# Causal attention with 75 used rows, half-sized first chunks, and scores for the exponentials placed ahead of scores for the maxima

**Profile.** How to read it: one execution, slowest core, us unless ns; L and a number is a source line. 1 busy time by engine, 2 the same in 40 slices (tenths; PEclk the granted TensorE clock), 3 DMA queues, 4 the chain that set the end, 5 groups by cost and what they waited for, 6 DMA issues and landing times. The chain is left out here.

```text
span 937.2 us, 14556 instructions; the slowest of 8 cores (925.0 to 937.2 us)
## 1 busy us (share of the span) xinstructions
PE 710.6 (76%) x5084; PEld 406.8 (43%) x5084; DVE 602.3 (64%) x1227; ACT 429.1 (46%) x854; POOL 417.2 (45%) x358
## 2 busy tenths in 40 slices
PE   3388687777679999869887898766566666888776
PEld 1011355454333343336665577542223333575465
DVE  4499534634499894277746585448899957747523
ACT  4544123323236667447643575436433414644542
POOL 3297202203011231379803785121699729814821
PEclk9689989987899999999989899989598898999888
DMA  5872000005611000011100011001466311100110
GB/s 151 259 199 67 11 1 23 12 1 125 153 53 53 2 2 2 25 41 37 36 13 13 12 36 37 1 17 48 159 202 211 102 54 23 36 13 12 24 24 12
DMA packets 19246, 53.85 MB, mean 57 GB/s; under 512 B 4223, under 2 KB 7231, under 8 KB 18223
## 3 DMA queue, kind: packets, MB, share of 16 engines
q1 hardware_dynamic: 19175, 52.94, 19.9%
HBM read 44.00 MB, written 1.64 MB: 49 GB/s over the span
## 5 line engine op out<-in xcount | busy, mean ns | idle before, releaser
L1731 DVE TENSOR_REDUCE causal_peak_parts<-psum 128x1 f32<-128x512 f32 (+3 forms) x152 | 91.0, 653 | 18.8 <-PE psum L1559 15.0
L1676 ACT ACTIVATE arena<-psum 128x512 f32<-128x512 f32 (+1 forms) x152 | 76.3, 583 | 40.2 <-PE psum L1594 40.0
L2497 POOL TENSOR_TENSOR arena<-arena,w_minus_half 128x16 f32<-128x16 f32 x27 | 78.6, 2910 | 34.2 <-DVE arena L2350 34.2
L1499 POOL TENSOR_SCALAR_AFFINE_SELECT arena<-arena 128x128 f32<-128x128 f32 (+2 forms) x88 | 30.2, 345 | 121.0 <-ACT arena L1676 117.5
L987 POOL TENSOR_TENSOR arena<-arena 128x1024 f32<-128x1024 f32 (+1 forms) x32 | 73.9, 2335 | 20.4 <-POOLq L680 13.8
L2240 ACT ACTIVATE arena<-psum,arena 128x128 f32<-128x128 f32 x208 | 56.6, 383 | 56.4 <-DVE arena L2366 56.4
L1986 PE MATMUL psum<-weights_layers,arena 128*128 128x512 f32 x108 | 59.1, 674 | 17.4 <-DVE arena L2339 10.1
L1556 PE MATMUL psum<-arena 128*128 128x512 bf16 (+3 forms) x192 | 57.9, 347 | 10.6 <-DMA causal_mask<-in_c_causal 6.2
L982 ACT ACTIVATE psum<-arena,weights_later 128x1024 f32<-128x1024 f32 x32 | 35.7, 1118 | 54.2 <-DVE arena L1016 52.3
L2492 POOL TENSOR_TENSOR arena<-arena 128x1024 f32<-128x1024 f32 x23 | 54.1, 2354 | 7.6 <-DVE arena L2339 7.6
L3255 PE MATMUL psum<-w_identb 128*128 128x512 bf16 x162 | 44.6, 429 | 12.5 <-PEq L581 3.8
(11 more groups left out here) (367 smaller groups left out, 1744.0 us busy)
## 6 DMA issues: line engine op xcount, KB each, us to landing
arena<-scan_rows_large SPq DMA_DIRECT2D x32, 512.0 KB, 4.4
arena<-scan_rows_small SPq DMA_DIRECT2D x32, 256.0 KB, 4.3
arena<-arena SPq DMA_DIRECT2D x54, 130.0 KB, 2.4
arena<-in_c_pads SPq DMA_DIRECT2D x4, 896.0 KB
weights_layers<-in_pack_layers SPq DMA_DIRECT2D x1, 3378.0 KB, 20.8
weights_later<-in_pack_later SPq DMA_DIRECT2D x1, 2094.5 KB, 12.3
arena<-causal_parts_q SPq DMA_DIRECT2D x9, 192.0 KB
arena<-causal_parts_k SPq DMA_DIRECT2D x9, 192.0 KB
```

Of the source, the lines that this page charges most:

```text
L1676: act.activation(probs_of(t)[:, heads[0]:heads[0] + len(heads), lo - half * BANK:hi - half * BANK], place, ACT.Exp, scale=SCALE).then_inc( ...
L1731: dve.tensor_reduce(part[:, heads[0]:heads[0] + len(heads), qt, part_of:part_of + 1].rearrange("p h a -> p (h a)"), place[:, 0:len(heads) ...
L2497: pool.tensor_tensor(RN[:, s4, :], SS[:, s4, :], k.minus_half[:, 0:2 * HEADS], ALU.pow).then_inc(rn_in.sem, 1)
```

**Timings so far.**

| | us |
|---|---|
| median of three executions | 940.28 |
| the profiled execution | 938.91 |
| its span, slowest core | 937.2 |
| TensorE busy | 710.6 |
| VectorE busy | 602.3 |
| ScalarE busy | 429.1 |
| maxima of this stage (VectorE, line 1731, 152 steps) | 91.0 |
| exponentials of this stage (ScalarE, line 1676, 152 steps) | 76.3 |

**Reference program.**

```python
def heads(W):
    return (x @ W).reshape(B, S, 16, 8).transpose(0, 2, 1, 3)
Q, K, V = heads(WQ), heads(WK), heads(WV)          # x is layer-normed, S = 1024
score = jnp.einsum('bhqd,bhkd->bhqk', Q, K) / sqrt(8)
score = score + mask                               # -inf above the diagonal
score = score - jnp.max(score, axis=-1, keepdims=True)
score = jnp.exp(score)
score = score / jnp.sum(score, axis=-1, keepdims=True)
out = jnp.einsum('bhqk,bhkd->bhqd', score, V)
return out.transpose(0, 2, 1, 3).reshape(B, S, E) @ WO
```

**Modification.** Chunks are taken as three first halves, then three second halves, and the last group as before, second half first. Where two steps could start at the same time in the ordering model, the exponentials' scores now come first and the maxima's last, and the model's costs of a maximum and an exponential are smaller. Contraction uses 75 rows, the maxima stand right behind the 72, and the constant has 3 rows in place of 56. Picks on TensorE make only the first half of group 0; its second half, and each half of the other groups, has its own store to DRAM, load and semaphore. The first split of the maxima reads PSUM directly. The values with their column of ones have two buffers and are filled for each chunk, not for each group.

```diff
-    CHUNKS = [(0, 0), (0, 1), (1, 0), (1, 1), (2, 0), (2, 1), (3, 1), (3, 0)]
+    CHUNKS = [(0, 0), (1, 0), (2, 0), (0, 1), (1, 1), (2, 1), (3, 1), (3, 0)]
...
-                options.append((max(pe, ready), 1, "ring"))
+                options.append((max(pe, ready), 3, "ring"))
...
-                    options.append((max(pe, ready, peaks[c]), 3, "second"))
+                    options.append((max(pe, ready, peaks[c]), 1, "second"))
...
-                act = max(act, pe + 0.25, value_end[tile - 4] + 0.2 if tile >= 4 else 0.0) + 0.2 + cols * 0.00084
-                act_end.append(act)
+                act = max(act, pe + 0.25, value_end[tile - 4] + 0.2 if tile >= 4 else 0.0) + 0.05 + cols * 0.00084
+                act_end.append(act + 0.12)
...
-                    cost = 0.15 + cols * 0.00104 if step[0] == "score" else 1.5
+                    cost = 0.08 + cols * 0.00104 if step[0] == "score" else 1.5
...
-                ring_end.append(dve)
+                ring_end.append(dve + 0.08)
...
-    PEAK = 96
+    PEAK = ROWS
+    USED = ROWS + PARTS
...
-            sp.dma_start(QK[ROWS:P, s, :, :], k.dram["c_pads"]).then_inc(cleared.sem, 16)
+            sp.dma_start(QK[ROWS:USED, s, :, :], k.dram["c_pads"]).then_inc(cleared.sem, 16)
...
-        PICKS = [(c, m, h) for c in range(HALVES) for m in range(2) for h in range(IN)]
+        PICKS = [(m, h) for m in range(2) for h in range(IN)]
...
+                for half in range(HALVES):
+                    for count in (first, second, third):
+                        sp.wait_ge(count.sem, count.at(2 * half + 2))
+                    if half == 0:
+                        for g in range(1, GROUPS):
+                            keep(g, 0)
+                        load_half(sp, 1, 0)
+                load_half(sp, 2, 0)
+                for g in range(GROUPS):
+                    keep(g, 1)
                 maxima(0)
-                load_round(sp, 2)
+                load_half(sp, 0, 1)
                 maxima(1)
-                load_round(sp, 3)
-                for g in range(2, len(CHUNKS)):
+                load_half(sp, 3, 0)
+                load_half(sp, 1, 1)
+                maxima(2)
+                load_half(sp, 2, 1)
+                load_half(sp, 3, 1)
+                for g in range(3, len(CHUNKS)):
                     maxima(g)
...
-    pads = np.zeros((P - 72, 2, 4 * SEQ), dtype=np.float32)
-    pads[24:27, 1] = 1.0
+    pads = np.zeros((3, 2, 4 * SEQ), dtype=np.float32)
+    pads[:, 1] = 1.0
```

More of the change, by code:

```diff
@@ L1348, in causal_attention @@
     V = k.arena6[:, 0:TOK].rearrange("p (r j c) -> p r j c", r=GROUPS, j=TPB)
-    VS = k.zpart(0).rearrange("p j (h e) -> p j h e", h=IN)
+    VS = [k.zpart(0).rearrange("p j (h e) -> p j h e", h=IN), k.arena6[:, TOK + 3 * P + 3 * SEQ:][:, 0:TOK].rearrange("p (j h e) -> p j h e", h=IN, e=STRIP)]
     scratch = k.arena6[:, TOK + 3 * P + SEQ:]
@@ L1361, in clear_first, with columns @@
         for s in range(SLOTS):
-            sp.dma_start(QK[ROWS:P, s, :, :], k.dram["c_pads"]).then_inc(cleared.sem, 16)
+            sp.dma_start(QK[ROWS:USED, s, :, :], k.dram["c_pads"]).then_inc(cleared.sem, 16)
     layernorm(k, turn=(FT, 0), sp_first=clear_first)
-    kept_q = nc.dram_tensor("causal_parts_q", (GROUPS, HALVES, PARTS, IN * HD, BANK), BF16).ap()
-    kept_k = nc.dram_tensor("causal_parts_k", (GROUPS, PARTS, IN * HD, SEQ), BF16).ap()
-    def q_columns(h, t, count=IN * BANK):
+    kept = nc.dram_tensor("causal_parts_kept", (GROUPS, HALVES, 2, PARTS, IN * HD, BANK), BF16).ap()
+    def columns(h, t, count=IN * BANK):
         first = t // BANK * IN * BANK + h * BANK + t % BANK
@@ L1377, in causal_attention @@
      peak, split, inverse, ready) = [k.count("causal_" + n) for n in names]
-    written = [k.count(f"causal_written{g}") for g in range(GROUPS)]
-    loaded = [k.count(f"causal_loaded{s}") for s in range(SLOTS)]
+    written = [[k.count(f"causal_written{g}_{half}") for half in range(HALVES)] for g in range(GROUPS)]
+    loaded = [[k.count(f"causal_loaded{g}_{half}") for half in range(HALVES)] for g in range(GROUPS)]
+    LOADS = 16 * (1 + PARTS)
     peaks_in = k.count("causal_peaks_in")
@@ L1391, in causal_attention, with load_half @@
         inv = sb("inverses", [P, HALVES, PER_HALF, IN])
-        low = sb("low", [IN * PER_HALF, 2, P])
+        low = sb("low", [IN * PER_HALF, P])
         lowb = sb("low_parts", [IN * PER_HALF, PARTS, P], BF16)
-        def load_round(sp, r):
-            sp.wait_ge(written[r].sem, written[r].at(48))
-            for a in range(PARTS):
[L1399 to L1403, removed]
+        def load_half(sp, r, half):
+            sp.wait_ge(written[r][half].sem, written[r][half].at(16))
+            cols = columns(0, half * BANK)
+            of_q = kept[r, half, 0].rearrange("c (e h) t -> (c e) (h t)", e=HD)
+            sp.dma_start(QK[0:ROWS, r, 0, cols], of_q.unsqueeze(0).broadcast_to([PARTS, PARTS * HD, IN * BANK])).then_inc(loaded[r][half].sem, 16)
+            for a in range(PARTS):
+                of_part = kept[r, half, 1, a].rearrange("(e h) t -> e (h t)", e=HD)
+                sp.dma_start(QK[a * PARTS * HD:(a + 1) * PARTS * HD, r, 1, cols],
+                             of_part.unsqueeze(0).broadcast_to([PARTS, HD, IN * BANK])).then_inc(loaded[r][half].sem, 16)
         CH = [(c, m) for c in range(TOK // BANK) for m in range(2)]
-        PICKS = [(c, m, h) for c in range(HALVES) for m in range(2) for h in range(IN)]
+        PICKS = [(m, h) for m in range(2) for h in range(IN)]
         def by_act(n):
-            return PICKS[n][0] == 1 or PICKS[n][2] % 2 == 0
+            return PICKS[n][1] % 2 == 0
         def wait_picked(eng, n):
@@ L1419, in picked_place @@
         def picked_place(n):
[L1420 to L1423, removed]
+            m, h = PICKS[n]
+            return QK[0:ROWS, 0, m, columns(h, 0, BANK)]
         CLEARED = SLOTS + 1
@@ L1443, in _ @@
                 sp.dma_start(mask[:, :], k.dram["c_causal"]).then_inc(cleared.sem, 16)
-                for count in (first, second, third):
-                    sp.wait_ge(count.sem, count.at(len(CH)))
                 def maxima(g):
                     r, half = CHUNKS[g]
-                    sp.wait_ge(split.sem, split.at(4 * g + 4))
                     for a in range(PARTS):
-                        into = QK[PEAK + a:PEAK + a + 1, r, 0, q_columns(0, half * BANK)].rearrange("a (p c) -> a p c", p=IN * PER_HALF)
+                        sp.wait_ge(split.sem, split.at(PARTS * g + a + 1))
@@ L1453, in maxima, with keep @@
+                        into = QK[PEAK + a:PEAK + a + 1, r, 0, columns(0, half * BANK)].rearrange("a (p c) -> a p c", p=IN * PER_HALF)
                         sp.dma_start(into, lowb[:, a, :]).then_inc(peaks_in.sem, 16)
-                def keep(g):
+                def keep(g, half):
                     rows = slice(g * IN * HD, (g + 1) * IN * HD)
-                    for half in range(HALVES):
-                        sp.dma_start(kept_q[g, half].rearrange("a q t -> q a t"), parts[rows, 0, :, half * BANK:(half + 1) * BANK]).then_inc(written[g].sem, 16)
-                    sp.dma_start(kept_k[g].rearrange("a q t -> q a t"), parts[rows, 1]).then_inc(written[g].sem, 16)
@@ L1461, in _ @@
[L1461 to L1464, removed]
+                    sp.dma_start(kept[g, half].rearrange("m a q t -> q (m a) t"),
+                                 parts[rows, :, :, half * BANK:(half + 1) * BANK].rearrange("q m a t -> q (m a) t")).then_inc(written[g][half].sem, 16)
+                for half in range(HALVES):
[5 more added lines that the diff above has]
+                        load_half(sp, 1, 0)
@@ L1477, in _ @@
                 cp.then_inc(ready.sem, 1)
-                pool.memset(VS, 0.0).then_inc(ready.sem, 1)
-                pool.wait_ge(ready.sem, ready.at(2))
-                pool.memset(VS[:, :, :, HD:HD + 1], 1.0).then_inc(ready.sem, 1)
+                for vs in VS:
+                    pool.memset(vs, 0.0).then_inc(ready.sem, 1)
                 pool.memset(part[:, :, :, :], MASKED).then_inc(ready.sem, 1)
@@ L1485, in _, with values @@
                     pool.tensor_tensor(parts[:, m, 2, of_c], REST[:, i % 2, :], parts[:, m, 1, of_c], ALU.subtract).then_inc(third.sem, 1)
[L1487 to L1491, removed]
+                def values(c):
+                    r, half = CHUNKS[c]
+                    used = (half + 1) * PER_HALF
+                    if c >= 2:
+                        pool.wait_ge(pv.sem, pv.at(order.last_tile[c - 2] + 1))
+                    pool.wait_ge(v_in.sem, v_in.at(half + 1))
+                    pool.tensor_copy(VS[c % 2][:, 0:used, :, 0:HD], V[:, r:r + 1, 0:used, :].rearrange("p r j (h e) -> p (r j) h e", h=IN)).then_inc(vs_in.sem, 1)
                 def cap_probs(j):
@@ L1499, in cap_probs @@
                     pool.affine_select(place, place, [[0, len(heads)], [1, P]], ALU.is_ge, 0.0, base=0, channel_multiplier=-1).then_inc(capped.sem, 1)
```

(58 more changed lines are left out.)

**Effect.** Run time went up by 4.2%.

The changed kernel takes 978.83 us (median of four, 977.89 to 980.59) against 940.1 us: a ratio of 1.042, interval 1.0395 to 1.0445. The profiled execution took 977.89 us, with a span of 976.2 us on its slowest core, core 5. Nearly all of the loss lies in the causal stage. Measured from the start of the first maximum to the start of the last exponential, the stage's length was 141.5 us before (median of the eight cores, 140.7 to 142.8) and is 183.4 us now (180.1 to 183.6), 41.9 us more; it begins 4.7 us earlier (first maximum at 239.8 us as a median over the cores, 244.5 before).

The account below looks back on a forecast made before the run. The causal stage was taken as bound by the mask wait, then a full TensorE, then ScalarE's leftover exponentials; 5 us from the fill, 1 from picks, 11 from the tail made 17, giving 923 us, 911 to 938 in 8 of 10 cases.

Parts of the forecast that it names:

- the tail: End of the causal stage: exponentials left behind the last maximum, about 30 us, could shrink to 17; 11 us taken as saved.
- TensorE's 120 us of score work: Middle of the causal stage: TensorE already full, 40 us hold about 100 of 304 score steps, so all want about 120 us.
- The other side: Causal stage: maxima starve, both engines alternate, stage grows about 5 us, to 945 us; slower by over 2% had chance 0.06.
- half-loads that come late: Causal stage: half-loads reaching the second chunk a little late cost some of the saving; no separate size given.
- The smaller fill: Head of the causal stage: small fills take away most of TensorE's 6.24 us wait for the mask; 5 us saved.
- the fewer picks: Before the first maxima: 24 pick matmuls (7.9 us) leave TensorE, having held maxima back perhaps 2 us; 1 us saved.
- Two rows: Causal stage readings: ScalarE's first exponential waits until 262.73 [rows 1]; VectorE has nothing left after 361 [rows 2, 3].

**Why the prediction was wrong.**

It forecast 923 us, 17 us saved, and the kernel lost 38.7 us, nearly all in the causal stage (from its first maximum to its last exponential, 183.4 us in place of 141.5).

**The main cause is the order of the scores.** The step that failed is that scores for the exponentials ahead of those for the maxima would fill ScalarE sooner and shrink the tail, with the middle held by TensorE's 120 us of score work in whatever order. With the new priorities and costs of the ordering model alone put into the kernel before, the stage grew from 141.5 to 166.2 us and VectorE's wait for scores from 14.7 to 41.8 us at nearly the same clock; with the order alone taken back out of the changed kernel the stage fell from 183.4 to 157.4 us, while the clock of 300 to 340 us rose from 0.69 to 0.87. TensorE takes its steps strictly in the order laid down. The old priority gives short alternating runs; the new one, as the ordering model lays it, gives this in the kernel before with only the order new, around one second-half chunk of each (r a step of VectorE's ring, nearly always scores for a maximum; s scores for an exponential; v values):

```
old  rsrsrssrssrrsrsvrssrsrvrrsrsrssrsrvrrsrsvrrrss
new  rrrrrrrrrrrrrrrrrrrrrrrsssrrssrsrsrssvsssvsssrrssvsssvsssrrssv
```

While the exponentials of one chunk are taken, few maxima of the next are made; when they run out, ScalarE has nothing until those maxima are made, turned and sent. By the starts and ends of these instructions a maximum and an exponential ran at the same time for 44.5 us of the stage before, and for 24.6 us with only the order new (core 3 of each): these 19.9 us of lost overlap are most of the loss, and the time in which neither ran grew from 19.3 to 25.6 us. TensorE was not the limit in such a turn: in two windows of 8 us in which VectorE was busy 7.52 and 7.66 us, TensorE was busy 6.55 and 5.29.

**The other side was named, and priced far too low.** The prediction had this very mechanism, maxima that starve and engines that alternate, as the way to a slower kernel, at 5 us. With the order alone changed ScalarE waited four times for 9.6 to 15.4 us (in the kernel before once, 8.2 us), and the stage lost 24.7 us.

**The clock was left out.** The prediction did not speak of it; its 120 us of score work come from 40 us in which the granted clock stood at 1.00, and it took that rate for the changed kernel. The kernel before with only its contraction cut from 128 to 75 rows had a granted clock of 0.65 in place of 0.96 between 260 and 300 us and a stage longer by 9.5 us; the changed kernel with 128 rows again had 0.87 in place of 0.69 between 300 and 340 us and a stage shorter by 13.6 us. With the old order in the changed kernel the rows were worth only 3.7 us (157.4 against 153.7).

**The transfers were mis-sized.** The prediction let half-loads that come late cost "some" of the saving. With rows and order both as before the changed kernel's stage was still 12.2 us longer than the old one. Issuing later loads behind the maxima took 5.8 us of that away and one wait of 8.2 us with it; what the other 6.4 us are was not taken apart further.

Taken one at a time, 24.7 for the order, 9.5 for the rows and 12.2 for the rest make 46.4 us, near the 41.9 measured, so they overlap by a few us. They act in different ways: with the 75 rows alone, and with rows and order put back, maxima and exponentials still ran together for 44.2 us, but neither ran for 27.2 and 30.8 us in place of 19.3; the changed kernel has both losses, 25.6 us together and 41.3 us of neither.

**What held.** The smaller fill paid about what was said: the wait of 6.24 us for the mask is gone, and with the fills of 896 KB put back (and 128 rows with them) the changed kernel's first maximum starts at 244.8 us in place of 239.8 (5 us forecast). The whole change brought it 4.7 us earlier, so of the 1 us for the fewer picks nothing is seen. The exponentials left behind the last maximum did shrink: the time from the last maximum to the last exponential fell from 26.9 to 22.3 us on the cores of the two pages, 4.6 where 11 was forecast, and to 20.9 us with the order alone; the middle lost far more. Two rows were read a little off, without weight in the sum: 262.73 us is the start of a table load, the first exponential follows at 264.0, and VectorE, said to have nothing left after 361, still splits maxima until 363.8.

**What to carry to other kernels.**

Where one in-order engine feeds two others, interleave their work finely: a priority that wins every tie serves one consumer in long runs and starves the other, and work that ran side by side (44.5 us here) no longer does (24.6 us). Cutting unused contraction rows did not shorten a matmul at a granted clock of 1.00 here (383 ns over 128 rows, 385 over 75) and cost granted clock (0.96 to 0.65); look at that column before and after. Keep small transfers that a turn waits for ahead of large loads in a queue.

**What was not expected of the hardware.**

In the changed kernel TensorE stood at 0.50 of its clock, the 1.2 GHz level, while the profile shows it busy 7.78 and 8.00 of 8 us (304 to 320 us) with scores over 75 rows; the kernel before, in the same stage and over 128 rows of which 53 held zeros, was at 1.00 with 8.00 of 8 us busy (320 to 328 us). The Trainium skill, page "TensorE: Matmul & The Clock Gate", Part 1, says that a clock gate follows how busy the engine has been lately. This trace does not bear that out where busy is what the profile counts: nearly 8 of 8 us did not keep the clock at the upper level, and the measurement decides.

In the changed kernel with 128 rows and the old order put back, the 16 DMA engines were busy 0.19 of the time at 79 GB/s while half-loads were on their way and the other engines all but stood (290 to 296 us). The Trainium skill, page "DMA: Bandwidth & Descriptors", "Rules for kernel authors", says that a transfer whose outermost dimension is a leading broadcast of c copies uses at most c engines where c is below 16. The loads of Q and K here begin with a broadcast of three, and 3 of 16 is 0.19: the trace agrees, and of the loads before the change K's had such a broadcast and Q's had not. No run here changes that shape, so what it would give back is open.
